# Both value jobs at the end of each slot of a pipelined attention kernel

## The edit

The list of jobs of a slot becomes four query-key jobs and then two value jobs; the value jobs fall into the banks A0 and A1, the query-key jobs into A0 to A3. ScalarE copies the jobs 2 and 3 where it copied 3 and 4. VectorE copies both values behind each other. The statistics of the next pair and the reciprocal of group 1 now stand ahead of both copies, and the filler and the reciprocal of group 2 behind both. In the last slots, which have value jobs only, the order stays as it was.

```diff
--- before.py
+++ after.py
@@ -33,7 +33,7 @@
 GROUPS = BATCHES // 4
 
 
-JOBS = [("qk", 0), ("qk", 1), ("v", 0), ("qk", 2), ("qk", 3), ("v", 1)]
+JOBS = [("qk", 0), ("qk", 1), ("qk", 2), ("qk", 3), ("v", 0), ("v", 1)]
 
 FIRST_JOBS = [("qk", 0), ("qk", 1), ("qk", 2), ("qk", 3)]
 LAST_JOBS = [("v", 0), ("v", 1)]
@@ -426,11 +426,11 @@
                 elif not second:
                     jobs(i, c, (0, 1))
                 if second:
-                    jobs(i, c, (3, 4))
+                    jobs(i, c, (2, 3))
                 if there(i, c):
                     exps(i, c, 2)
                 if not (first or second):
-                    jobs(i, c, (3, 4))
+                    jobs(i, c, (2, 3))
 
             wq_hi(0).then_inc(w_hi, 1)
             weights_hi(Wk_hi, Wk_raw, 0, ld_wk0).then_inc(w_hi, 1)
@@ -602,22 +602,22 @@
                     add_y(i, c - 2)
                 if early:
                     early()
+                if soon and there(i, c):
+                    values_copy(i, c, 0)
+                    values_copy(i, c, 1)
                 if there(i, c):
-                    values_copy(i, c, 0)
-                    if soon:
-                        values_copy(i, c, 1)
                     inverse(i, c, 1)
                 if second:
                     pair_stats(0, 1)
-                    values_copy(0, 1, 1)
+                if c % 2 == 0 and not soon:
+                    pair_stats(i, c // 2 + 1)
+                if there(i, c) and not soon:
+                    values_copy(i, c, 0)
+                    values_copy(i, c, 1)
                 if filler:
                     filler()
-                if c % 2 == 0 and pair_there(i, c, 1):
-                    pair_stats(i, c // 2 + 1)
                 if there(i, c):
                     inverse(i, c, 2)
-                if there(i, c) and not soon and not second:
-                    values_copy(i, c, 1)
 
             def wq_split(n):
                 dve.wait_ge(w_hi, 2 * n + 1)
```

## The computation

```python
q, k, v = layernorm(x) @ Wq, ctx @ Wk, ctx @ Wv      # 32 x 128 x 1024, 16 heads
dots = (q_h @ k_h.T) * SCALE                          # masked, causal
x = x + tanh(g_xattn) * ((softmax(dots) @ v_h) @ Wo + bo)
x = x + tanh(g_ffn) * ffn(layernorm(x))
```

## Where the time went without the edit

| | |
|---|---|
| time, median of 3 runs | 447.67 us (447.67 to 448.21) |
| the profiled execution's own time | 447.54 us |
| its span | 445.7 us |
| TensorE (PE) busy | 439.2 us (99%) |
| VectorE (DVE) busy | 349.4 us (78%) |
| ScalarE (ACT) busy | 323.6 us (73%) |
| GpSimd (POOL) busy | 209.6 us (47%) |
| chain that ended last, share of PE | 92% |
| granted TensorE clock | 0.999 |

### Profiler output for the unedited kernel

The page is one execution under the profiler, slowest core; times in us unless marked ns, Lnnn a source line. Parts: engine busy times, 40 slices in busy tenths (PEclk is TensorE's granted clock), DMA queues, the critical chain, the costliest instruction groups (busy, mean ns, idle before and its releaser), DMA issues.

```text
span 445.7 us, 13339 instructions
## 1 busy us (share of the span) xinstructions
PE 439.2 (99%) x4454; PEld 404.1 (91%) x4454; DVE 349.4 (78%) x1637; ACT 323.6 (73%) x1260; POOL 209.6 (47%) x223
## 2 busy tenths in 40 slices
PE   8999999999999999999999999999999999999997
PEld 6889999999999999999999999999999988889897
DVE  4898787888878787889788888888988899745441
ACT  5788877777777777777778887877777777744531
POOL 3575554535453545363636455356555455412420
PEclk9999999999999999999999999999999999999999
DMA  7960000000000000000000000000000000001102
GB/s 232 397 270 2 3 2 1 0 0 0 0 0 0 0 0 1 1 1 2 2 2 1 1 3 1 2 2 2 1 3 2 2 2 2 1 0 49 47 25 73
DMA packets 4659, 12.71 MB, mean 29 GB/s; under 512 B 896, under 2 KB 1536, under 8 KB 4352
## 3 DMA queue, kind: packets, MB, share of 16 engines
q1 hardware_dynamic: 4032, 10.88, 6.4%
q10 hardware_dynamic: 576, 1.18, 0.8%
HBM read 9.96 MB, written 2.10 MB: 27 GB/s over the span
## 4 chain that ended last, share of the span: by engine, by line
PE 92%; DVE 4%; DMA 1%; ACT 1%; issue 1%; POOL 0%; SPq 0%; DVEq 0%; POOLq 0%
PE A L839 14%; PE O L874 13%; PE T L854 13%; PE O L886 13%; PE A L792 11%; PE A L794 10%; PE A L793 10%; PE T L1050 6%; DVE prob L525 2%; DMA prob<-in_L_xattn_Wk 1%; PE O L1019 1%; DVE v L498 0%; DVE qk L556 0%; ACT prob L376 0%; POOL Wk_lo L286 0%
## 5 line engine op out<-in xcount | busy, mean ns | idle before, releaser
L249 POOL TENSOR_TENSOR prob<-prob,invsum 128x512 f32<-128x512 f32 x128 | 133.5, 1046 | 178.1 <-DVE invsum L533 178.1
L376 ACT ACTIVATE prob<-prob,rowmin 128x128 f32<-128x128 f32 x512 | 198.4, 396 | 0.0
L525 DVE CUSTOM_DVE_ANT_0 prob<-A,bias,rstd 128x128 f32<-128x128 f32 x512 | 144.0, 348 | 20.2 <-PE A L839 19.7
L376 ACT ACTIVATION_READ_ACCUMULATOR prob<-prob,rowmin 128x1 f32 x512 | 100.3, 196 | 0.0
L385 ACT ACTIVATE probT<-T 128x512 f32<-128x512 f32 x64 | 37.7, 589 | 80.2 <-PE T L854 80.1
L854 PE MATMUL T<-ident,prob 128*128 128x128 f32 x512 | 68.8, 276 | 0.1
L839 PE MATMUL A<-qk 64*128 64x128 f32 x1024 | 66.2, 279 | 0.6 <-issue 0.3
L874 PEld LDWEIGHTS O<-probT,v 128*64 128x64 f32 x1024 | 55.3, 137 | 12.1 <-issue 12.1
L839 PEld LDWEIGHTS A<-qk 64*128 64x128 f32 x1024 | 59.9, 188 | 6.5 <-issue 5.6
L874 PE MATMUL O<-probT,v 128*64 128x128 f32 x1024 | 63.0, 276 | 0.4 <-DVE probT L539 0.4
L886 PE MATMUL O<-Wo_sb,headT 128*128 128x128 f32 x512 | 62.9, 275 | 0.0
(11 more groups left out here) (152 smaller groups left out, 705.4 us busy)
## 6 DMA issues: line engine op xcount, KB each, us to landing
XC<-in_xc SPq DMA_DIRECT2D x1, 3072.0 KB, 20.5
out<-X SPq DMA_DIRECT2D x7, 256.0 KB, 2.0
X<-in_x SPq DMA_DIRECT2D x1, 1664.0 KB, 13.5
XC<-in_xc SPq DMA_DIRECT2D x2, 256.0 KB, 6.0
XC<-in_xc SPq DMA_DIRECT2D x1, 512.0 KB, 9.5
Wo_sb<-in_L_xattn_Wo SPq DMA_DIRECT2D x1, 512.0 KB, 10.2
maskb<-in_mask_BxS_bf SPq DMA_DIRECT2D x1, 448.0 KB, 20.3
X<-in_x ACTq DMA_DIRECT2D x1, 384.0 KB, 6.7
```

Source lines behind the costliest of these rows:

```text
L249: pool.tensor_tensor(pr, pr, invsum[:, c % 2, 4 * g:4 * g + 4].unsqueeze(2) .to_broadcast([P, 4, P]), ALU.mult).then_inc(prob_done, 1)
L376: e = act.activation(prob[:, c % 2, h, :], prob[:, c % 2, h, :], ACT.Exp, bias=rowmin[:, c % 2, h:h + 1], scale=-1.0, accum_out=rowsum[:, ...
L525: m = dve.tensor_tensor_reduce(prob[:, c % 2, h, :], A[g][:, n * P:n * P + P], bias[:, c % 2, :], rstd[:, k:k + 1], FMAX, ALU.add, ALU.min ...
```

## On the chip

The edit cost 0.98% of the run time.

The changed kernel takes 452.03 us (median of 4 runs, 451.61 to 452.58) against 447.94 us before (447.67 to 448.26): a ratio of 1.0098, 95% interval 1.0083 to 1.0113. It is slower, by 4.1 us; the prediction had 1.4 us and a range that ended at 450.2. The profiled execution took 451.86 us, with a span of 450.1 us against 445.7.

What follows compares the result with a forecast made beforehand. The prediction took TensorE as the bound where the change acts. Three long-filler slots at about 0.6 us each make 1.8 us, less savings from shorter statistics: about 1.4 us slower, 449.1 us, range 447.4 to 450.2.

Steps and rivals of the forecast that it cites:

- TensorE bounds the kernel and the order of jobs brings nothing by itself: Stretch from 280 to 360 us: TensorE busy for all 80.00 us; reordering the same matmuls was to gain nothing.
- most slots lose nothing: Most slots: VectorE and GpSimd not late for TensorE; second value copy starts 1.79 us ahead of scores, lasts 0.69 us.
- The gain of 0.3 us in the first slots: First slots, TensorE not yet full: earlier query-key copies gain 0.3 us; with partly absorbed fillers, 447.4 us.
- VectorE would be late through a filler: Odd slots 23, 25, 27, 29: filler now starts after both value copies, about 1.1 us ahead of the scores.
- the long fillers: Group statistics or normalisation on VectorE in odd slots 23, 25, 27 and 29, claimed as the exception that costs time.
- each long filler stalls TensorE by about 0.6 us: Slots 23, 25, 27: late masking delays GpSimd's product, stalling TensorE about 0.6 us each; slot 29 probably pays little.
- 1.56 us for three normalise operations to 2.1 us for four: VectorE's normalisation filler: three of four operations take 1.56 us, so all four were to take about 2.1 us.
- the expected 0.9 us of delay: Long-filler slots: masking starts some 2.4 us after the scores begin instead of 1.43 us, 0.9 us later.
- a slack of the kind that the prediction read (0.26 us): GpSimd's product ends at 307.41 us, TensorE wants it at about 307.67; a later shift beyond 0.26 us stalls TensorE.
- The predicted 1.4 us: Whole kernel: three long-filler slots make 1.8 us, less what shorter statistics save, about 1.4 us slower in all.

## Looking back

### Why the direction was right and the size wrong

**The main cause.** The kernel became 4.1 us slower (452.03 against 447.94 us), and 3.1 us of it are two waits of TensorE. VectorE's filler, the extra work that it does in some slots (a slot is the work on one sequence), was moved behind both value copies, and in slots 21 and 28 that filler (`add_lora`) reads PSUM banks that TensorE's attention is about to overwrite. TensorE stands 1.54 us in each of the two slots by the waits of the changed kernel. With these two fillers alone put ahead of the copies, the kernel took 448.08 us, a ratio of 1.0003 to the kernel before (0.9989 to 1.0016). With VectorE's new order and TensorE's old one it took 451.87 us and showed the same 3.1 us.

**That TensorE bounds the kernel and the order of jobs brings nothing by itself: right in the median.** With all fillers ahead of the copies, the new job order took 447.73 us, 0.9994 of before (0.9979 to 1.0009). In a single execution its plain slots lasted 11.68 or 11.79 us against 11.71 before, which the prediction put at nothing.

**That most slots lose nothing: right for TensorE's waits.** From slot 2 to slot 15 no attention and no scores of the changed kernel waited. The gain of 0.3 us in the first slots, named as the way to the other side, did not come: slot 1 lasted 11.46 us after 11.47.

**That VectorE would be late through a filler: right. Through which one: wrong.** The prediction named the long fillers only, statistics and normalisation in the slots 23, 25, 27 and 29, and put all shorter ones at nothing without a reason. The addition of the LoRA product lasts only 0.75 us, but it releases the banks, and `attend` waits for it by name (`lora_read`). This is the failed step, and 3.1 us were left out by it. So the forecast of a slower kernel came true partly by luck: the slots that it rested on gave 0.25 us, and the LoRA slots, which it did not name, gave 3.1.

The same path acts, smaller, in slot 16. There the filler (`weight_max`) reads bank O1, and the second half of the attention overwrites it. In the changed kernel the filler is through at 207.70 us, 0.99 us into the attention, and the weight load of the second half (PEld is TensorE's weight load) waits for it:

```profile
206.71 2.13 PE L874 MATMUL O<-probT,v 128*64 128x128 f32 x32
...
207.43 0.27 DVE L670 TENSOR_REDUCE wmax<-O 2x1 f32<-2x128 f32 x1
...
207.75 0.85 PEld L874 LDWEIGHTS O<-probT,v 128*64 128x64 f32 x16 [0.19 <-DVE wmax L670]
```

The attention took 2.13 us instead of the usual 1.97. In the kernel before, this filler began 1.28 us ahead of the attention (204.71 against 205.99 us) and cost nothing.

**That each long filler stalls TensorE by about 0.6 us: wrong in size and in path.** Statistics in slot 23 cost 0.25 us, in slot 24. Normalisation in slot 25 cost nothing. Statistics in slot 27 cost nothing either: slot 28 lasted 12.13 us both with the LoRA fillers alone put ahead of the copies and with all fillers put ahead. The prediction extended 1.56 us for three normalise operations to 2.1 us for four. In the kernel before all four took 1.81 us, since one of them lasted 1067 ns beside a GpSimd product of 1.05 us. Behind the copies they took 1.11 us, as the changed kernel's timeline shows for VectorE at the end of slot 25 and for the scores of slot 26:

```profile
314.55 1.38 DVE L498 COPY v<-A 128x512 f32<-128x512 f32 x2 [1.53 <-PE A L794]
315.85 1.11 DVE L729 TENSOR_SCALAR xn<-X,f_meanvar,f_rstds 128x128 f32<-128x128 f32 x4
316.87 0.17 DVE L533 RECIPROCAL invsum<-rowsum 128x4 f32<-128x4 f32 x1
316.96 1.26 DVE L546 COPY headT<-O 128x512 f32<-128x512 f32 x2
...
317.03 2.06 PE L839 MATMUL A<-qk 64*128 64x128 f32 x32
...
318.46 0.35 DVE L525 CUSTOM_DVE_ANT_0 prob<-A,bias,rstd 128x128 f32<-128x128 f32 x1 [0.24 <-issue]
```

Masking begins 318.46 - 317.03 = 1.43 us after the scores, just as before, so nothing was left of the expected 0.9 us of delay. The Trainium skill ("SBUF — State Buffer", "SBUF: two separate sides") says that a VectorE operation in a two-port mode and a GpSimd operation exclude each other for a whole instruction; by that rule the 1067 ns are one operation held up by GpSimd. In the kernel before the same shows again in slot 29 (1066 ns), and no operation of that line lasted over 347 ns in the changed kernel, where none of them met GpSimd work. That agrees; what mode the operations ran in, no run here shows.

The one stall that did come from a long filler, in slot 24, went through GpSimd's own queue and not through a late mask. The reciprocal of group 2, now behind the statistics, released the first product below only at 293.9 us and so pushed back everything behind it on GpSimd:

```profile
293.96 1.04 POOL L249 TENSOR_TENSOR prob<-prob,invsum 128x512 f32<-128x512 f32 x1 [3.31 <-DVE invsum L533]
294.96 0.73 POOL L243 TENSOR_TENSOR X<-X,gbias 128x256 f32<-128x256 f32 x1
295.64 0.61 POOL L258 CAST tT_hi<-XC 128x512 fp32r<-128x512 f32 x1
296.43 1.27 POOL L261 TENSOR_TENSOR tT_lo<-XC,tT_hi 128x512 fp32r<-128x512 f32 x1 [0.18 <-POOL tT_hi L258]
297.66 1.04 POOL L249 TENSOR_TENSOR prob<-prob,invsum 128x512 f32<-128x512 f32 x1
```

The last of these is what TensorE's transposes need; its input was ready at 297.31 us, so it began 0.35 us late, and it ended at 298.70, after the 298.55 or so at which the transposes wanted it. The mask was late too, but only by 0.15 us (it began 1.58 us after the scores). By itself that would have cost nothing: a product begun at 297.31 would have ended at about 298.35. So a slack of the kind that the prediction read (0.26 us) was there; the order of GpSimd's queue was missing from it.

**What else it left out.** TensorE's matmuls themselves ran slower in the slots 2 to 18 of the profiled execution, 0.08 us each or 1.4 us in all, of which 1.2 us in the 15 plain ones (last section).

**Why the whole was off.** Of the 4.80 us between slot 1 and slot 31, 3.15 are the LoRA fillers, about 0.45 the waits in slots 16, 17 and 24 (0.17, 0.04 and 0.25), and the rest is rhythm: some 1.4 us lost up to slot 18, 0.2 us won behind it. The predicted 1.4 us stood on the long fillers of slots 23, 25 and 27, which cost 0.25 us together.

### What to carry to other kernels

When work moves behind a wait on an in-order engine, list for each moved piece who waits for it and when, not how long it is: a 0.75 us operation that releases a buffer cost twice 1.54 us, while longer ones that nobody needed soon cost next to nothing. The Trainium skill ("Perfetto Trace Analysis", "Tensor Engine Instruction (MATMUL, LD_WEIGHTS)") calls the queues of ScalarE, VectorE and GpSimd strictly first in, first out; the trace agrees, as the addition stood behind 1.98 us of waiting that it had no part in. Work that fills idle time belongs ahead of the wait it is to fill, so where a job order changes, place the fillers anew for where the wait now is, and check each slot that differs from the plain one.

### What the runs showed of the hardware

The same instructions ran in two rhythms. With four query-key jobs and then two value jobs, slots 2 to 13 lasted 11.68 us in one profiled execution (all fillers ahead of the copies) and 11.78 to 11.79 us in two others (the changed kernel, and the one with the LoRA fillers alone ahead), with the instructions of every engine in those slots identical and the granted clock at 1.00. The 24 query-key matmuls took 2.81 or 2.91 us, counted from the first to the first value matmul. By their starts in the traces nearly all of them follow each other at 113 to 114 ns in the fast rhythm and at 117 to 119 ns in the slow one.

Both steps occur with the old job order too, so the order does not own the slow one. In a plain slot of the kernel before (11.71 us) the query-key matmuls go at 113 to 114 ns up to the first value job, at about 117 ns for the first three steps behind it, and after one of 123 and one of 118 ns at 113 to 114 ns again. With VectorE's new order and TensorE's old one, the slots 18, 22 and 23 had some 117 to 119 ns steps from their first job on and lasted 11.74 to 11.75 us. What was seen with the new job order only is a slot in which nearly all of these steps are slow, and that slot after slot.

In both executions that ran slots 2 to 18 slowly, the matmuls of slot 19 were fast again, behind a short wait of its transposes, and the changed kernel's later plain slots lasted 11.68 to 11.70 us. With the new job order and VectorE's old order, one execution changed between the rhythms several times. The rhythm is also a likely reason for the scatter of the kernel with all fillers ahead: its ten runs fall into 446.26 to 447.35 us and 448.11 to 449.15 us.

What selects the rhythm isn't settled. A shift of ScalarE is not it: in slots 4, 8, 12 and 18 its work begins at the same times after the scores in the fast and the slow executions, within 0.02 us. Only the projection matmuls step differently there, and what depends on them comes 0.11 us later.
